# Per-destination softmax of a graph layer: through HBM rows, or kept on chip

## What was changed

The logits and the exponentials no longer pass through HBM. PE takes every 56th column of `lg` per head and position and transposes it into PSUM as 112 partitions of 128 edges, and ACT copies it out; the way back is the mirror image. The segment borders are made from the destination list before the long loop. A forward scan and a backward scan are run per head without a start value; the carries of both across the partitions are made in one exchange, and applied with two running masks by two operations per head. The subtraction is moved to POOL, per head, and ACT takes the exponential per head. The clipping at zero is gone. The zero rows of `d_v` are stored in the first layer.

```diff
@@ -181,6 +180,7 @@
 
 
         AREA = 24576
+        SC_END = 15360
         area = sb("area", [P, AREA])
 
 
@@ -331,28 +331,32 @@
         p8_xs = [c.take(XC * P) for _ in range(4)]
         p8_hid = [c.take(U * P) for _ in range(2)]
         p8_wk = [c.take(2 * OK) for _ in range(2)]
+        p8_kv = c.take(G * 2 * OK)
+        p8_pr = c.take(U * OK)
+        c.at = max(c.at, SC_END)
         lg = area[:, c.at:c.at + NT * H2]
         p8_c = c.take(XC * 2 * OK)
         c.at += NT * H2 - XC * 2 * OK
-        p8_kv = c.take(G * 2 * OK)
-        p8_pr = c.take(U * OK)
-
-        NG = NT * H2 // P
-        pA_row = [sb(f"scan_row{i}", [P, 512]) for i in range(2)]
+        assert c.at <= AREA
+        sg_i = p8_kv[:, 0:SCL].bitcast(i32)
+        sg_f = p8_kv[:, SCL:2 * SCL]
+        sg_pi = p8_pr[:, 0:1].bitcast(i32)
+        sg_pf = p8_pr[:, 1:2]
+
         c = Cut()
         pS_a = c.take(H2 * SCL)
         pS_f = c.take(H2 * SCL)
-        pS_dv = c.take(SCL)
-        pS_di = c.take(SCL, dt=i32)
-        pS_pm = c.take(SCL)
-        pS_new = c.take(SCL)
-        pS_v1 = c.take(SCL)
-        pS_l = c.take(64)
+        segnew = w_t[:, 0:SCL]
+        pS_v1 = agg_f[:, 0:SCL]
+        pS_mf = xwi_t[:, 0:SCL].bitcast(f32)
+        pS_ml = t1[:, :, :].rearrange("p w d -> p (w d)")[:, 0:SCL]
         pS_tr = c.take(8 * P, rows=8)
-
+        assert c.at <= SC_END
+        pS_l = small[:, 8:64]
+        pS_ex = area[:, AREA - NTR * H2:AREA]
 
         c = Cut()
-        pB_ex = c.take(NTR * H2)
+        pB_ex = pS_ex
         pB_v = [c.take(U * OK) for _ in range(2)]
         pB_vx = c.take(U * VW).rearrange("p (k c) -> p k c", c=VW)
         pB_oh = c.take(U * P).rearrange("p (k c) -> p k c", c=P)
@@ -456,6 +460,9 @@
             sp.wait_ge(S("st_xw1"), 16 * 12)
             barrier(sp, 2)
 
+            for r in range(2):
+                sp.dma_start(d_v[:, NT:NTR, :].rearrange("p t c -> p (t c)")[:, r * 256:(r + 1) * 256], p3_z.bitcast(f32)
+                             ).then_inc(S("st_v0"), 16)
             with sp.Fori(0, NQ // 2) as w2:
                 for h in range(2):
                     sp.wait_ge(S("adj_out"), w2 * 4 + (2 * h + 5))
@@ -501,6 +508,18 @@
                 sp.dma_start(p8_b2[:, j * OK:(j + 1) * OK], A[f"L2_gnn_{n}_b2"].partition_broadcast(64)
                              ).then_inc(S("ld_c"), 16)
             shuffled = is_unsorted(sp)
+
+            def segments(rows):
+                flat = rows.rearrange("t e -> (t e)")
+                sp.dma_start(sg_i[0:SCP, :], flat[0:NT * P].rearrange("(p j) -> p j", p=SCP)).then_inc(S("ld_seg"), 16)
+                with nc.allow_non_contiguous_dma(reason="one word a row"):
+                    sp.dma_start(sg_pi[1:SCP, :], flat[SCL - 1:SCL - 1 + (SCP - 1) * SCL].rearrange("(p j) -> p j", j=SCL)[:, 0:1]
+                                 ).then_inc(S("ld_seg"), 16)
+
+            with sp.If(shuffled):
+                segments(o_rows["dst"])
+            with sp.Else():
+                segments(A["dst"])
             with sp.If(shuffled):
                 sp.dma_start(p8_sh, o_a9.rearrange("p t s -> p (t s)")).then_inc(S("ld_c"), 16)
             with sp.Else():
@@ -537,46 +556,9 @@
             for h in range(2):
                 v_store(h, slice(NT - G + h * U, NT - G + (h + 1) * U), NT - G + (h + 1) * U + 2)
             for h in range(2):
-                sp.wait_ge(S(f"st_v{h}"), 16 * NIT)
+                sp.wait_ge(S(f"st_v{h}"), 16 * NIT + (32 if h == 0 else 0))
             barrier(sp, 7)
 
-            lg_v = d_lg.rearrange("s h e -> (s h) e")
-            ex_v = d_ex.rearrange("s h e -> (s h) e")
-            rows_g = [min(4, NG - 4 * g) for g in range(-(-NG // 4))]
-            for g, n in enumerate(rows_g):
...
-            sp.wait_ge(S("v_zero"), 1)
-            sp.dma_start(d_v[:, NT:NTR, :], pB_v[0].rearrange("p (t c) -> p t c", c=OK)).then_inc(S("st_v0"), 16)
-            sp.wait_ge(S("st_v0"), 16 * (NIT + 1))
             barrier(sp, 8)
 
             with sp.Fori(0, NB // 2) as b2:
@@ -679,7 +661,13 @@
                     pool.indirect_dma_start(out=p8_qg[t % G], out_offset=None, in_=d_q,
                                             in_offset=bass.IndirectOffsetOnAxis(ap=dst_t[:, t:t + 1], axis=0)
                                             ).then_inc(S(f"g_q{t % G}"), 16)
-            for n in range(7, 11):
+            barrier(pool, 7)
+            for h in range(H2):
+                pool.wait_ge(S("ex_max"), h + 1)
+                a = pS_a[0:SCP, h * SCL:(h + 1) * SCL]
+                nc.gpsimd.tensor_tensor(a, a, pS_f[0:SCP, h * SCL:(h + 1) * SCL], ALU.subtract).then_inc(S("ex_sub"), 1)
+            barrier(pool, 8)
+            for n in range(9, 11):
                 barrier(pool, n)
 
 
@@ -802,8 +790,26 @@
             act_tiles(NIT - 1, True)
             barrier(act, 7)
 
-            act.wait_ge(S("ex_sub"), 1)
-            nc.scalar.activation(pS_a[0:SCP, :], pS_a[0:SCP, :], ACT.Exp).then_inc(S("ex_done"), 1)
+            for h in range(H2):
+                act.wait_ge(S("lg_tr"), h + 1)
+                for j, n in enumerate((4, SCT - 4)):
+                    last = nc.scalar.activation(pS_a[0:SCP, h * SCL + j * 512:h * SCL + j * 512 + n * P],
+                                                ps[0:SCP, h % 4 * 2 + j, 0:n * P], ACT.Copy)
+                last.then_inc(S("lg_row"), 1)
+            ex4 = pB_ex[:, 0:NT * H2].rearrange("e (p s h) -> e p s h", s=SCT, h=H2)
+            for h in range(H2 + 1):
+                if h < H2:
+                    act.wait_ge(S("ex_sub"), h + 1)
+                    a = pS_a[0:SCP, h * SCL:(h + 1) * SCL]
+                    nc.scalar.activation(a, a, ACT.Exp).then_inc(S("ex_done"), 1)
+                if h > 0:
+                    g = h - 1
+                    act.wait_ge(S("ex_tr"), h)
+                    for j, n in enumerate((4, SCT - 4)):
+                        last = nc.scalar.activation(ex4[:, :, j * 4:j * 4 + n, g],
+                                                    ps[:, g % 4 * 2 + j, 0:n * SCP].rearrange("e (s p) -> e p s", p=SCP),
+                                                    ACT.Copy)
+                    last.then_inc(S("ex_col"), 1)
             barrier(act, 8)
 
             act.sem_inc(S("accB"), 1)
@@ -1139,6 +1145,15 @@
             L(V.tensor_tensor(b2r[32:33, :], p8_b2[32:33, :], b2r[32:33, :].bitcast(f32), ALU.subtract))
             barrier(dve, 6)
 
+            q = slice(0, SCP)
+            dve.wait_ge(S("ld_seg"), 32)
+            V.tensor_copy(sg_pf[q, :], sg_pi[q, :])
+            L(V.tensor_copy(sg_f[q, :], sg_i[q, :]))
+            V.tensor_tensor(segnew[q, 1:SCL], sg_f[q, 1:SCL], sg_f[q, 0:SCL - 1], ALU.is_gt)
+            L(V.tensor_tensor(segnew[q, 0:1], sg_f[q, 0:1], sg_pf[q, :], ALU.is_gt))
+            L(V.memset(segnew[0:1, 0:1], 1.0))
+            L(V.tensor_scalar(segnew[q, :], segnew[q, :], -BIG, None, ALU.mult))
+
             dve.sem_inc(S("xs_made"), G)
             dve.sem_inc(S("q_used"), G)
             dve.sem_inc(S("kv_made"), 2)
@@ -1237,100 +1252,51 @@
             dve.wait_ge(S("lg_made"), NT)
             barrier(dve, 7)
 
-            rows_g = [min(4, NG - 4 * g) for g in range(-(-NG // 4))]
-            for g, n in enumerate(rows_g):
-                dve.wait_ge(S("lg_tr"), g + 1)
...
-            V.tensor_copy(pS_l[q, 8:9], pS_l[q, 0:1]).then_inc(S("sc_in"), 1)
+            new = segnew[q, :]
+            V.memset(pS_v1[q, SCL - 1:SCL], 0.0)
+            V.tensor_copy(pS_v1[q, 0:SCL - 1], segnew[q, 1:SCL])
+            V.memset(pS_tr, 0.0)
+            none = pS_f[q, (H2 - 1) * SCL:H2 * SCL]
+            L(V.memset(none, 0.0))
+            V.tensor_tensor_scan(pS_mf[q, :], none, new, 0.0, ALU.add, ALU.min)
+            L(V.tensor_tensor_scan(pS_ml[q, ::-1], none, pS_v1[q, ::-1], 0.0, ALU.add, ALU.min))
+            F = [pS_f[q, h * SCL:(h + 1) * SCL] for h in range(H2)]
+            for h in range(H2):
+                dve.wait_ge(S("lg_row"), h + 1)
+                L(V.tensor_tensor_scan(F[h], new, pS_a[q, h * SCL:(h + 1) * SCL], -BIG, ALU.add, ALU.max))
+            f3 = pS_f[q, :].rearrange("p (h j) -> p h j", h=H2)
+            V.tensor_copy(pS_l[q, 8:16], pS_mf[q, SCL - 1:SCL].to_broadcast([SCP, 8]))
+            V.tensor_copy(pS_l[q, 24:32], pS_ml[q, 0:1].to_broadcast([SCP, 8]))
+            V.tensor_copy(pS_l[q, 32:40], segnew[q, 0:1].to_broadcast([SCP, 8]))
+            L(V.tensor_copy(pS_l[q, 0:8], f3[:, :, SCL - 1]))
+            for h in range(H2):
+                L(V.tensor_tensor_scan(F[h][:, ::-1], pS_v1[q, ::-1], F[h][:, ::-1], -BIG, ALU.add, ALU.max))
+            V.tensor_copy(pS_l[q, 16:24], f3[:, :, 0]).then_inc(S("sc_in"), 1)
             T = [pS_tr[:, i * P:(i + 1) * P] for i in range(8)]
             dve.wait_ge(S("sc_tr"), 1)
-            L(V.memset(pS_tr, 0.0))
-            L(V.tensor_copy(T[0][:, 0:SCP], ps[0:8, 2, 0:SCP]))
-            L(V.memset(T[2][:, 0:1], -1.0))
```

(144 more changed lines are left out.)

## The program it belongs to

```python
attn = jnp.einsum('ehd,ehd->eh', q[edge_src], k)
amax = jax.ops.segment_max(attn, edge_src, num_segments=n)
ex = jnp.exp(attn - amax[edge_src])
denom = jax.ops.segment_sum(ex, edge_src, num_segments=n)
alpha = ex / (denom[edge_src] + 1e-16)
upd = jax.ops.segment_sum(v * alpha[..., None], edge_src, num_segments=n)
```

## Where the time went without the edit

| | |
|---|---|
| time, median of 3 | 4950.23 us (4949.05 to 4954.08) |
| the profiled execution | 4953.91 us |
| its span | 4952.2 us |
| busy share of the span | PE 83%, DVE 74%, POOL 54%, ACT 32% |
| last matmul of the long loop | starts at 3982.03 us |
| first DVE instruction of the loop after the softmax (L1344) | starts at 4178.93 us |
| 4020 to 4060 us: busy of 40 us | DVE 31.32, PE 1.39, ACT 0.00, DMA share 0.11 |
| ACT copy of 128x512 out of PSUM (L739) | 0.60 us |
| DVE memset of 112x896 (L1253) | 0.81 us |
| third exchange across partitions | from 4092.66 us (L1303) to 4096.36 us (start of L1318) |

### Profiler output for the unedited kernel

One profiled execution on the slowest core, in us unless ns is written; L12 is line 12 of the kernel. 1 busy time (PEld: TensorE's weight loads), 2 busy tenths in 40 slices (PEclk: granted clock), 3 DMA queues, 4 the chain that ended last, 5 costly groups with the idle time before them and its releaser, 6 DMA issues. The chain is left out here.

```text
span 4952.2 us, 103197 instructions
## 1 busy us (share of the span) xinstructions
PE 4088.1 (83%) x28704; PEld 3444.3 (70%) x28705; DVE 3686.6 (74%) x7911; ACT 1594.0 (32%) x3453; POOL 2691.4 (54%) x2501
## 2 busy tenths in 40 slices
PE   1887787777769779999999999999999922777767
PEld 0444444444449669999999999999999922556532
DVE  3477777777655469999999999999999965776631
ACT  0222222333314334444444444444444400000000
POOL 3577777777700057777777777777777700000000
PEclk9899999999969889999999999999999955988778
DMA  2111112222315343333322222222222223443235
GB/s 49 65 31 44 50 50 63 69 75 77 75 48 198 111 98 80 82 81 82 81 82 82 81 81 81 82 81 81 82 82 82 82 65 86 123 116 110 85 137 193
DMA packets 309247, 421.10 MB, mean 85 GB/s; under 512 B 68957, under 2 KB 199197, under 8 KB 302654
## 3 DMA queue, kind: packets, MB, share of 16 engines
q1 hardware_dynamic: 229726, 312.00, 19.4%
q0 software_dynamic: 79456, 108.36, 10.8%
HBM read 312.21 MB, written 107.92 MB: 85 GB/s over the span
## 5 line engine op out<-in xcount | busy, mean ns | idle before, releaser
L1422 PE MATMUL ps<-area 128*128 128x391 bf16 (+4 forms) x8706 | 1487.9, 310 | 389.2 <-DVE area L1053 187.2
L1422 PEld LDWEIGHTS ps<-area 128*128 128x128 bf16 (+1 forms) x8706 | 1025.7, 158 | 849.2 <-DVE area L1053 285.9
L673 POOL DMA_INDIRECT area<-d_x,src_t x784 | 850.9, 1085 | 556.9 <-DVEq L164 318.3
L656 POOL DMA_INDIRECT area<-d_xw,xwi_t x880 | 924.4, 1050 | 320.1 <-issue 226.7
L679 POOL DMA_INDIRECT area<-d_q,dst_t x784 | 874.9, 1116 | 244.8 <-issue 235.9
L1422 PE MATMUL ps<-c_a,xh 128*128 128x256 f32 x3920 | 966.0, 281 | 0.0
L762 ACT ACTIVATE xh<-ps 128x640 fp32r<-128x640 f32 x784 | 554.0, 707 | 1157.4 <-PE ps L1426 1042.7
L1426 PE MATMUL ps<-ident,area 128*128 128x128 f32 x4688 | 681.1, 276 | 252.5 <-DVE area L1024 69.5
L1422 PE MATMUL ps<-c_b,xh 128*128 128x256 f32 x3136 | 778.8, 281 | 0.0
L1422 PEld LDWEIGHTS ps<-c_a,xh 128*128 128x128 f32 x3920 | 739.6, 189 | 0.0
L1426 PEld LDWEIGHTS ps<-ident,area 128*128 128x128 f32 x4688 | 550.3, 144 | 260.1 <-DVE area L1024 69.8
(11 more groups left out here) (319 smaller groups left out, 4461.7 us busy)
## 6 DMA issues: line engine op xcount, KB each, us to landing
area<-d_adj SPq DMA_DIRECT2D x50, 1562.5 KB, 6.5
area<-d_v SPq DMA_DIRECT2D x220, 256.0 KB, 2.6
d_v<-area SPq DMA_DIRECT2D x197, 256.0 KB
area<-in_edge_attr SPq DMA_DIRECT2D x392, 128.0 KB
d_adj<-area SPq DMA_DIRECT2D x50, 782.0 KB, 3.3
area<-d_xw,xwi_t POOLq DMA_INDIRECT x880, 2.5
area<-d_x,src_t POOLq DMA_INDIRECT x784, 2.4
area<-d_q,dst_t POOLq DMA_INDIRECT x784, 2.8
```

Of the source, the lines that this page charges most:

```text
L656: pool.indirect_dma_start(out=p3_msg[i % RM], out_offset=None, in_=d_xw, in_offset=bass.IndirectOffsetOnAxis(ap=xwi_t[:, i:i + 1], axis=0) ...
L673: pool.indirect_dma_start(out=p8_xg[t % G], out_offset=None, in_=d_x, in_offset=bass.IndirectOffsetOnAxis(ap=src_t[:, t:t + 1], axis=0)).t ...
L1422: return nc.tensor.matmul(out, lhsT, rhs, start=start, stop=stop, **kw)
```

## Timing with the edit

New time over old: 0.975, so faster.

The kernel takes 4827.12 us (median of 4, 4822.44 to 4829.42) where it took 4949.64 us (median of 4): ratio 0.975, 95% interval 0.9733 to 0.9767, that is 122.5 us less. Timed a second time, the pair gave 4841.08 and 4958.21 us, ratio 0.9772 (0.9748 to 0.9795), that is 117.1 us less.

The account below looks back on a forecast made before the run. The prediction took one serial chain on DVE to bound the softmax stage: terms of 71 us plus 1 to 3 of start, 194 to about 74. Less border loads, net gain about 118 us: 4832 us, 8 in 10 between 4820 and 4850.

Parts of the forecast that it names:

- Main cause: Softmax stage: one serial chain, carried by DVE, is the limit; the stage falls from 194 to about 74 us.
- PE and ACT feed the scans without a wait: Softmax stage start: transposes and copies feed a head in less than its scan's 2.05 us; masks take about 6.5 us.
- Forward and backward scans and one exchange, 37.8 us: Softmax stage on DVE: forward scans 16.4 us, backward scans 16.4, four small copies and the single exchange 5.
- 16 border operations in 18 us: Softmax stage after the exchange: 16 DVE operations of 112x896 at 1.09 us each, with gaps 18 us.
- a POOL that is slow or slows DVE: Softmax stage: less gain if POOL needs over 2.3 us per subtraction or slows DVE; 4843 at 3.5 us a head.
- A tail of 8 us: Softmax stage end: last head's subtraction 2 us, exponential 1, transposes 2, copies 1.2, memsets and barrier 2; some 8.
- Borders made before the long loop, 2 to 3 us of loads, DVE's 3 us hidden: Ahead of the long loop: border loads cost 2 to 3 us; the first gather's 3.7 us wait hides DVE's 3.
- No other gain or loss outside the stage: Outside the softmax stage the sum counted only border loads, 2 to 3 us, and 3 us of hidden DVE work.
- The strongest way to slower, a long loop longer by 0.2 us a tile: Long loop: moved buffers and shifted waits cost 784 tiles 0.2 us each, 157 us in all; chance of slower 0.02.

## Review

### Why the prediction came out right, and where it was off

The forecast was 4832 us, 118 us less; measured were 4827.1 us, 122.5 us less, and 117.1 us less the second time. It was right in the main cause and in most terms. One term of its sum was 12 us too small, and gains that it had no term for made up for that, so that the number came so close is in part luck.

**Main cause: right.** The softmax stage is one serial chain between two barriers, so what leaves the chain leaves the time. It fell from 196.9 to 85.9 us, by 111.0 us. A kernel with the transposes on chip and the borders made early, but the old scans, had a stage of 116.6 us: the way of logits and exponentials through HBM, with the borders, cost 80 us, the two extra scan rounds and the unstaggered end 31 us.

**PE and ACT feed the scans without a wait: right.** The masks were to take 6.5 us with 1 to 3 us of start; the first scan of logits began 9.9 us behind the long loop's last matmul. All 56 transposes in are done in 7.83 us though they read every 56th column, and no wait stands before a forward scan. Eight scans take 16.43 us before and after.

**Forward and backward scans and one exchange, 37.8 us: right.** From 3970.43 to 4008.22 it is 37.8 us.

**16 border operations in 18 us: wrong, the step that failed.** They took 30.0 us (4008.22 to 4038.21). The step took 1.09 us an operation and let POOL subtract beside DVE at a guessed 2 us, each at its own speed. Alone POOL's subtraction does take 2.09 us and DVE's border operation 1.15 us. But beside each other they took turns: POOL's subtraction rose to 2.93 us, a head's second border operation to 2.86 us, and a head cost 3.95 us. The prediction named a POOL that is slow or slows DVE as a way to lose and priced 3.5 us a head at 11 us more; it gave it no place in its sum. With the subtraction moved to DVE itself all border operations fell to 1.15 us and the stage to 80.8 us, with eight more operations on DVE. There the two border operations of a head take 2.37 us (4030.12 to 4032.49), 19.0 us for eight heads, so 11 of the 12 us too few are the turns with POOL and 1 is the size of the operation. The Trainium skill, page "SBUF — State Buffer", section "SBUF: two separate sides", says that a DVE operation with two SBUF inputs and a GpSimd (POOL) operation that reads SBUF take a shared pair of ports as an exclusive lock for the whole instruction. This trace agrees: once POOL has ended DVE runs 0.94 us more of its 1.15, and once DVE has ended POOL runs 1.93 us more of its 2.09. The Trainium skill, page "GPSIMD Engine Reference", section "Elementwise — side-by-side cycle accounting", gives about 2.6 cycles an element for this operation at 1.2 GHz, an estimate of 1.9 us for 896; the trace has 2.09.

**A tail of 8 us: right.** 8.2 us from DVE's last border operation to the next loop.

**Borders made before the long loop, 2 to 3 us of loads, DVE's 3 us hidden: nearly right.** From the store of `d_x`, ahead of these loads, to the first DVE operation of the long loop it is 73.3 us before and 76.9 us after, 3.6 more. The loads cost 2.95 of this: DVE's first operation on loaded data comes 64.46 us behind that store before and 67.41 after. DVE's 2.7 us of work on the borders are hidden but for 0.7: the first gather is now waited for less, as the timeline after shows (before it was 3.73 us):

```profile
1747.54 1.66 DVE L1166 TENSOR_TENSOR area<-area 128x640 f32<-128x640 f32 x2 [1.51 <-DMA area<-d_x,src_t]
```

**No other gain or loss outside the stage: wrong, in the kernel's favour.** POOL begins its second block of work at 2.5 us in place of 9.8. One tiny POOL subtraction added to the kernel before did the same, with a time ratio of 0.9974 (0.9963 to 0.9985). By the first layer's long row of stores 5.0 us of this are left in one pair of profiles (321.8 and 316.8 us) and 8.2 in the other (324.9 and 316.7).

**What the sum made of it.** The stage gave 111 us where 120 were forecast. The forecast counted it from 2.5 us behind the last matmul, as 194 us before and 74 after; counted so, it took 194.4 and 83.4 us. The border operations cost 12 us more, and until the first scan it took 7.4 us where some 10 were allowed (the terms of the forecast add up to 70.3 us and not to its 71, and the most was taken for the start). Outside the stage some 7 us came from POOL's start, which the forecast did not have, and from the long loop 4.6 us in one pair of profiles and 2.2 in the other (next paragraph).

**The strongest way to slower, a long loop longer by 0.2 us a tile: did not happen.** From its first DVE operation to its last matmul it took 2217.6 us before and 2213.0 after; the second time 2218.4 and 2216.2. The kernel before with the added POOL subtraction took 2217.6, and the three other kernels with the changed buffers 2213.4, 2214.0 and 2214.4. So the loop came out shorter with the change in every profile, by 1.4 to 5.4 us; which of its edits does this was not tested.

### What to carry to other kernels

In a stage between barriers, write down the chain of the engine that carries it, piece by piece; the rounds of scans, taken from a row of the same operation and size, came out at the same 16.43 us here. Before elementwise work like this is given to POOL beside a busy DVE, add the durations and do not take the larger: 1.15 + 1.15 + 2.09 us, less 0.44 in which they overlap, is the 3.95 us measured, and DVE alone did the same in 3.38 (4030.12 to 4033.50 in the kernel with the subtraction on DVE). And compare two profiles of the same kernel before a difference outside the change is explained: one of the kernel before had 14.5 us that the other had not.

### What was not expected of the hardware

- One POOL subtraction that runs some 4000 us into the program decided when POOL passed from its first memset to its first iota: at 2.5 us in four profiles of the three kernels that have one, at 9.5 to 10.0 us in four profiles of the three that have none. What POOL does in the 7 us between was not found; the wait shows only as issue. No kernel had the subtraction at another place.
- TensorE's granted clock can come up at very different points of the same work. The same 100 matmuls took 40.9 us in one profile of the kernel before and 26.3 us in another. Ahead of them PE had been idle for 14.1 us in both, and then done 25 transposes, in 5.5 us at 0.50 (1.2 GHz) in the first and in 5.2 us at 0.75 on the mean in the second. In the first the clock then was 1.00 (2.4 GHz) from 1397.4 to about 1401 us and fell back to 0.50 with PE at work (busy in 40.7 of these 40.9 us); there it stayed until the matmuls ended at 1438.6. In the second, and in the changed kernel, it was 1.00 for all 100. Behind it, in the aggregation, the first 20 us held 106 matmuls in the changed kernel and 66 in the one with the subtraction on DVE, which has the same code there. The Trainium skill, page "TensorE: Matmul & The Clock Gate", section "HAM oscillation — how this bites in real kernels", describes a clock that falls back when PE waits between short pieces of work. The fall in the 14.1 us without work agrees with it: in the first profile the clock was 1.00 in the 16 matmuls ahead of that wait and 0.50 in the transposes behind it. The fall at about 1401 us, with PE busy, is of another kind, and no run here settles what made it.
- The kernel before itself took 4949.6, 4958.2 and 4963.7 us in three sets of runs, so a time is compared only with the kernel before in the same set.
